# A one-layer transformer block in which the two-row engine loop and the embedding-turn loops become straight program text

## The diff under test

`over_rows` calls the pass for each of its 34 numbers in Python, so that all row numbers, semaphore counts and addresses are constants. `embed_turns` does the same for the turns. One address that was a register slice (`bass.ds`) becomes a constant slice (`bass.ts`). Places that chose between a register and an integer row now always take the integer form. The order of the work on each engine stays.

```diff
--- before.py
+++ after.py
@@ -273,21 +273,15 @@
 
         def over_rows(eng, iteration):
 
-
-            for b in range(4):
+            for b in range(BATCH + 2):
                 iteration(Row(b, b % 2, False))
-            with eng.Fori(2, BATCH // 2 - 1) as pair:
-                iteration(Row(2 * pair, 0, True))
-                iteration(Row(2 * pair + 1, 1, True))
-            for b in range(BATCH - 2, BATCH + 2):
-                iteration(Row(b, b % 2, False))
 
         FILL = [Row(-2, 0, False), Row(-1, 1, False)]
 
         def embed_turns(eng, row, r, turn_of):
 
             if row is FILL[1] and r in EMBED_AT:
-                with eng.Fori(*EMBED_AT[r]) as turn:
+                for turn in range(*EMBED_AT[r]):
                     for i in range(TURN):
                         turn_of(turn, i, r)
 
@@ -702,7 +696,7 @@
                     dve.wait_ge(code_loaded[i], 16)
                 else:
                     part = [first <= EMBED_AT[r][0] < last for first, last in CODE_PARTS].index(True)
-                    codes = code_part[part][:, :, bass.ds((b - TURN * CODE_PARTS[part][0]) * SEQ, SEQ)]
+                    codes = code_part[part][:, :, bass.ts(b - TURN * CODE_PARTS[part][0], SEQ)]
                     dve.wait_ge(part_loaded[part], 16)
                 await_count(dve, emb_ready, b - 1)
                 dve.tensor_scalar(onehot[i % 2], codes, code_id[:, 0:1], None,
```

## The computation

```python
y = tanh(concat(emb1[x // 128], emb2[x % 128]) @ W.T + b)          # tokens, 32 x 512 x 64
wei = einsum('bhtd,bhsd->bhts', q, k) * scale                      # q, k, v from layernorm(h)
wei = wei + ALIBI_SLOPES[:, None, None] * rel
wei = softmax(where(causal, wei, -inf), axis=-1)
out = einsum('bhts,bhsd->bhtd', wei, v) @ Wo + bo
h = h + attention(layernorm(h))
h = h + layernorm(h) @ ffn_weight.T + ffn_bias
```

## The kernel as it stood

| | before |
|---|---|
| time, median of 3 runs (lowest to highest) | 1032.51 us (1030.10 to 1033.47) |
| span of the profiled execution | 1029.3 us |
| TensorE (PE) busy | 903.5 us, 88% |
| VectorE (DVE) busy | 765.0 us, 74% |
| ScalarE (ACT) busy | 699.9 us, 68% |
| GpSimd (POOL) busy | 692.7 us, 67% |
| share of the 16 DMA engines taken by the kernel's own queue | 47.6% |
| instruction transfers (two queues) | 96 packets, 0.93 MB |
| chain of waits that ended last: TensorE, issue, VectorE, ScalarE | 71%, 10%, 8%, 5% |

### Its profile

How to read it: one execution, slowest core, us unless ns; L and a number is a source line. 1 busy time by engine, 2 the same in 40 slices (tenths; PEclk the granted TensorE clock), 3 DMA queues, 4 the chain that set the end, 5 groups by cost and what they waited for, 6 DMA issues and landing times.

```text
span 1029.3 us, 27039 instructions
## 1 busy us (share of the span) xinstructions
PE 903.5 (88%) x7495; PEld 637.8 (62%) x7495; DVE 765.0 (74%) x3072; ACT 699.9 (68%) x1540; POOL 692.7 (67%) x839
## 2 busy tenths in 40 slices
PE   2768999989989898998989898998989899899985
PEld 2656666656656565666657566665656566566653
DVE  3448888868778686877868687886868778688762
ACT  3335787867857576875758677675868767577673
POOL 7003888876858587785868678585868858588850
PEclk8867999999989898998989899898989989899997
DMA  5636555555535454552545455354545535455400
GB/s 189 214 83 144 135 125 124 126 119 119 123 79 129 92 124 111 128 124 69 129 102 124 100 129 128 74 124 103 124 95 129 129 77 123 109 124 115 99 8 11
DMA packets 84776, 116.18 MB, mean 113 GB/s; under 512 B 30852, under 2 KB 34500, under 8 KB 83908
## 3 DMA queue, kind: packets, MB, share of 16 engines
q1 hardware_dynamic: 84680, 115.25, 47.6%
HBM read 9.09 MB, written 4.26 MB: 13 GB/s over the span
## 4 chain that ended last, share of the span: by engine, by line
PE 71%; issue 10%; DVE 8%; ACT 5%; SPq 2%; DMA 2%; DVEq 1%; ACTq 0%; POOL 0%; POOLq 0%
PE m_bank L901 18%; PE o_bank L936 15%; PE s_bank L919 14%; PE l_bank L949 6%; PE b_bank L1002 5%; DVE unused L724 3%; PE a_bank L981 3%; PE b_bank L1021 3%; ACT log_sum L576 2%; ACT probs L536 2%; PE a_bank L970 2%; PE a_bank L971 2%; DVE nm_parts L738 2%; SPq L404 1%; PE b_bank L1012 1%
## 5 line engine op out<-in xcount | busy, mean ns | idle before, releaser
L724 DVE CUSTOM_DVE_ANT_0 unused<-m_bank,causal 128x512 bf16<-128x512 f32 (+3 forms) x1024 | 457.2, 484 | 127.6 <-PE m_bank L901 105.7
L536 ACT ACTIVATE probs<-s_bank 128x512 f32<-128x512 f32 x640 | 370.4, 597 | 101.6 <-PE s_bank L919 98.4
L462 POOL TENSOR_SCALAR_AFFINE_SELECT probs<-probs 128x640 f32<-128x640 f32 (+2 forms) x384 | 173.0, 482 | 281.2 <-ACT probs L536 280.9
L901 PE MATMUL m_bank<-stack 98*128 98x512 f32 (+3 forms) x1024 | 313.8, 369 | 26.7 <-DVE row_max L724 18.1
L919 PE MATMUL s_bank<-stack 100*128 100x512 f32 (+3 forms) x1024 | 279.1, 335 | 20.4 <-ACT probs L536 20.3
L901 PEld LDWEIGHTS m_bank<-stack 98*128 98x128 f32 x1024 | 181.8, 198 | 172.8 <-DVE row_max L724 76.8
L343 POOL TENSOR_TENSOR tail<-probs 128x768 f32<-128x768 f32 x124 | 227.1, 1832 | 10.3
L919 PEld LDWEIGHTS s_bank<-stack 100*128 100x128 f32 x1024 | 189.6, 197 | 45.4 <-issue 18.2
L936 PE MATMUL o_bank<-probs,values 128*32 128x512 f32 (+3 forms) x2048 | 197.7, 460 | 2.1 <-DVE mixed L767 2.1
L346 POOL TENSOR_TENSOR tail<-tail,probs 128x512 f32<-128x512 f32 x124 | 159.0, 1282 | 9.7
L349 POOL TENSOR_TENSOR tail<-tail,probs 128x256 f32<-128x256 f32 x124 | 90.7, 731 | 9.7
(11 more groups left out here) (104 smaller groups left out, 1146.6 us busy)
## 6 DMA issues: line engine op xcount, KB each, us to landing
stack<-nat SPq DMA_DIRECT2D x768, 128.0 KB, 2.3
stack<-codes_scratch SPq DMA_DIRECT2D x3, 2048.0 KB, 9.7
out_dram<-out_sb SPq DMA_DIRECT2D x32, 128.0 KB, 2.2
probs<-codes_scratch SPq DMA_DIRECT2D x4, 256.0 KB, 6.7
probs<-codes_scratch SPq DMA_DIRECT2D x1, 1024.0 KB, 11.8
stack<-nm_rows SPq DMA_DIRECT2D x64, 16.0 KB
probs<-in_L_attn_Wq_dram SPq DMA_DIRECT2D x2, 64.0 KB, 4.4
probs<-in_L_attn_Wk_dram SPq DMA_DIRECT2D x2, 64.0 KB, 3.7
```

What stands on the lines that cost most here:

```text
L462: ins = pool.affine_select(out=part, in_=part, compare_op=ALU.is_ge, fill=0.0, base=0, pattern=[[0, width], [1, P]], channel_multiplier=-1)
L536: act.activation(probs[:, g, half, k, :], s_bank[idx % 2][:], ACT.Exp).then_inc(exp_done, 1)
L724: ins = dve.tensor_tensor_reduce(out=unused[:, r % 2, col:col + extent * P], in0=src[:, col:col + extent * P], in1=causal[:, SEQ - extent ...
L901: ins = pe.matmul(dst[:, col:col + extent * P], st[0:ALIBI_ROWS, 0, head, diag:diag + P], st[0:ALIBI_ROWS, 1, head, 0:extent * P], start=T ...
```

## Measured

New time over old: 0.9264, so faster.

The straight kernel takes 956.02 us (median of 4 runs, 952.34 to 959.15), against 1032.1 us before (4 runs beside it). The ratio is 0.9264, 95% interval 0.9238 to 0.9290. The profiled execution spans 953.3 us against 1029.3 us, 76.0 us less.

What follows compares the result with a forecast made beforehand. TensorE was taken to set the pace, busy 25.66 of 26.38 us per row. 1032.5 us less 82.8 us for the row loop's branches and 2 us for the embedding turns gave 948 us, range 940 to 966.

Steps and rivals of the forecast that it cites:

- The price per branch: Row loop, passes 4 to 29: removing twelve backward branches saves 6.9 us each, clock loss included, 82.8 us in all.
- Register counts cost nothing: Looped rows: register arithmetic for wait counts adds nothing on the path, 26.36 us looped against 26.38 us written out.
- Straight text can be delivered: Row passes: instructions arrive fast enough; otherwise each of 25 passes pays 6.9 us, giving 1120 us, called unlikely (slower: 0.03).
- The time of a straight pass: Row passes 4 to 29: 26.4 us each, 660 us for 25 passes instead of 742.78 us.
- The embedding turns: Embedding turns: losing three backward branches per engine, one showing weight loads held 2.31 us, saves an estimated 2 us for all.
- The wait for VectorE's max parts: Row with the backward branch: TensorE stands 3.25 us waiting for VectorE's late max parts, then matmuls run at half clock.

## Afterwards

### Why the prediction was right, and where it missed

**The main cause: one engine's loop body was fetched anew at each backward branch.** The kernel before had twelve backward branches of its row loop. At each, VectorE's next instruction of the loop came only 3.2 us behind the branch and, a few instructions later, nothing came for another 2.1 to 2.3 us, while TensorE waited for its results. With VectorE alone in a loop the kernel took 1018.4 us; with the other four engines in the same loop and VectorE straight it took 949.7 us; fully straight 956.0 us; fully looped 1032.1 us. The trace of the fully looped kernel has the same at each branch: VectorE's next register instruction stands 3.19 us behind the branch, that of the other engines 0.25 to 0.33 us. The instruction queues show the fetching: the fully looped kernel moved 0.93 MB for 0.44 MB of program text, VectorE alone looped 1.81 MB for 1.32 MB, 41 KB more per branch in both; with VectorE straight and the other four looped it was 0.67 MB for 0.66 MB. At each branch of the fully looped kernel one packet of instructions begins 1.0 to 1.5 us behind the branch, ahead of the end of the first silence, and one 3.7 to 4.3 us behind it, ahead of the end of the second.

**The price per branch (forecast: 6.9 us, twelve times, 82.8 us): right.** It was forecast from the 25 passes as a whole, 742.78 us against 25 x 26.4 us. Read pass by pass in the kernel before, the twelve with a branch took 33.35 us on average and the thirteen without 26.36 us, 6.99 us less. With four passes in the loop and so five branches, each cost 7.0 us and the kernel took 988.4 us. The price follows the number of branches and not the number of looped passes. It is not the same in every kernel: with VectorE alone looped it was 5.5 us.

**What a branch costs is VectorE's delay plus TensorE's clock.** In one branch pass of the kernel before (32.97 us), TensorE was busy 28.01 us instead of 25.66, and idle 4.96 us instead of 0.72: 4.2 us are waiting and 2.4 us are the same matmuls taking longer, part of them at half clock. At the branch of 519 us the clock was 1.00 up to the wait, fell to 0.50 (1.2 GHz) while TensorE stood, and was 1.00 again from 531 us on, although the matmuls had resumed at 526.4. With VectorE's loop alone, where TensorE's second wait was 0.25 us at one branch instead of 1.16, the clock stood at 0.50 for 6.8 us at each of the first five branches and for 3.4 us at each of the last seven (from 583.1 to 586.5 us at one). The passes of the five took 32.6 us on average and those of the seven 31.6 us; in the fully looped kernel the clock stood at 0.50 for 6.8 us at every branch and the passes took 33.35 us. The second silence of VectorE struck ahead of the same instruction of its text in both kernels (about the 576th), but the loop begins three instructions earlier where VectorE alone is looped, so that one more score operation got through before it. What share of the difference of 1.5 us is this, and what share comes from the other engines' branches, wasn't separated.

**Register counts cost nothing: right, on weaker ground than it seemed.** The forecast compared a looped pass of 26.36 us with one of 26.38 us, taken for straight text, that was looped too. Against the truly straight passes (26.5 us) it holds as well. With four engines looped the pass took 26.43 us, straight 26.53 us.

**Straight text can be delivered: right.** The forecast held it unlikely that each pass would lack instructions as a branch pass does, which would have given 1120 us. The evidence for it was passes 2 and 3 of the kernel before, 26.5 us each, not the window of pass 4 that was quoted. The straight kernel loads 1.50 MB of instructions against 0.93 MB, and its passes show no gap at first use. With VectorE alone looped the traffic was 1.81 MB, more than for straight text.

The Trainium skill, page "Runtime: NRT & Kernel Launch", section "Instruction fetch mechanics", states that an engine fetches its instructions in sequence and ahead, in blocks of 256, and that a taken branch whose target lies outside the two blocks at hand waits for a fetch. These runs agree that a long body is fetched again and a short one isn't: bodies of 315, 386 and 625 instructions on VectorE and ScalarE paid about 3 us, bodies of 76 to 196 on ScalarE, GpSimd and SyncE 0.3 us. In the sizes they differ in part, and there the measurement decides. VectorE's 315 instructions are fewer than two blocks of 256 and paid at every branch (that they lay across three blocks isn't excluded). The packets of its queue q14 were of 8 KB, some 130 instructions, and not of a whole block. The same section gives TensorE's store room for 2048 instructions. TensorE paid nothing for a body of 945, more than two blocks of 256, and 3.6 to 4.1 us for one of 1863, less than 2048. The Trainium skill's "Advanced Engine Details and Errata", section "Control Flow Timing", gives about 108 ns for a compare and branch; the cheap branches here showed 0.04 to 0.2 us for the instruction, and the dear ones 3 us until the next on VectorE and ScalarE.

**The place of the 8 us by which the time missed 948.** Three terms of the sum were off; by spans they add up to 8.8 us.

- The time of a straight pass was taken as 26.4 us. It is 26.53 us: 25 x 0.13 = 3.2 us. The prediction called the pass with 26.38 us "written out", but it was pass 4, the first of the loop. The two that were written out ahead of it, passes 2 and 3 of the kernel before, had taken 26.49 and 26.50 us: looped passes were the wrong model for straight text.
- The embedding turns were to give 2 us; the stretch up to pass 4 took 2.2 us more, a miss of 4.2 us. With the turns' loops alone put back the kernel took 954.3 us, no more than without them, so the term was nothing. The 2.31 us ahead of the weight loads of a turn was a pause that did not set the pace. What made the stretch longer shows in the clock: between 88 and 100 us TensorE was granted 0.89 before and 0.50 in the straight kernel. It isn't the turns: with the same straight turns but four engines looped in the rows it was 0.86 and pass 4 began at 176.97 us, with the turns' loops back and the rows straight it was 0.56 and pass 4 began at 178.72 us. Why the clock came back later is open.
- Behind pass 29 the straight kernel took 1.3 us more; it has a stretch of 6 us at 0.50 near its end (920 to 926 us). Why the clock fell there was not pursued. Whether such stretches make the straight kernel's wider spread, 952 to 959 us over its runs, isn't shown.

**The wait for VectorE's max parts (forecast as the way on which the loss travels): right, but the deeper cause wasn't named.** The prediction said that VectorE "came late" and didn't say why. The trace had it: ahead of VectorE's first operation behind the branch stand 2.91 us of `<-issue`, which says that no semaphore was missing.

**A rival of the analysis afterwards fell.** In eleven of twelve branch passes one small VectorE operation of 0.17 us took 1.7 to 1.8 us, ending with a GpSimd addition. With these additions cut to 8 columns the branch passes stayed at 33.15 us (33.35 before), since the second silence of VectorE lay under that hold. A long operation beside a long pass was no proof that it caused it.

### What to carry to other kernels

Count the instructions of a loop body on each engine by itself: on VectorE and ScalarE a branch was nearly free with 196 or fewer, and left a silence of about 3 us, on VectorE with a second one soon after, with 315 or more. On TensorE, matmuls counted, the step lay between 945 and 1863. One engine over that size is enough to stall a pipeline in which the others wait for it; writing out that engine's text alone gave all of the gain here (949.7 us), and a longer body trades fewer branches for stalls on more engines. In a profile the signs are "issue" ahead of the first operation behind the branch, instruction queues that move more bytes than the program text has, and here a lower granted clock in every second pass.

### What was not expected of the hardware

- **A shared way of VectorE and GpSimd costs in undisturbed text.** Cutting GpSimd's tail additions took the straight kernel from 956.0 to 938.6 us, though TensorE is busy 97% of a pass and GpSimd's work seemed hidden. VectorE's small operation on the row maxima has a median of 0.48 us with the additions in full and 0.18 us with them cut. The tile view of the straight kernel, and then that of the straight kernel with the cut (duration min/median/max in ns):

```profile
L729 DVE TENSOR_SCALAR nm_parts<-row_max x64: 144/479/910, 80.0 to 912.3; 128x16 fp32r<-128x16 f32 x64
```

```profile
L736 DVE TENSOR_SCALAR nm_parts<-row_max x64: 139/175/779, 80.0 to 899.1; 128x16 fp32r<-128x16 f32 x64
```

In the kernel before, VectorE's small operation at 523.04 us ended at 524.71, and GpSimd's addition that had begun at 522.88 ended at 524.68. The Trainium skill, page "SBUF — State Buffer", section "SBUF: two separate sides", describes an exclusive lock on a port pair that GpSimd and certain operations of VectorE share, where the loser waits for the other's whole instruction. The trace agrees with that. How much of the 17 us is this hold and how much an earlier end of the tails wasn't separated.

- **Four looped engines beat straight text by 6.4 us** (949.7 against 956.0 us), in one run against four. The traces put 2.5 us of it into passes 4 to 28 and the rest at the ends, where the stretches at clock 0.50 differ between the kernels; its cause is open.
